# Gated experts run on sorted token-expert pairs, routed inside the attention before them

**Trace summary.** The page is one execution under the profiler, slowest core; times in us unless marked ns, Lnnn a source line. Parts: engine busy times, 40 slices in busy tenths (PEclk is TensorE's granted clock), DMA queues, the critical chain, the costliest instruction groups (busy, mean ns, idle before and its releaser), DMA issues.

```text
span 2177.5 us, 43127 instructions
## 1 busy us (share of the span) xinstructions
PE 1791.1 (82%) x14929; PEld 1359.4 (62%) x14929; DVE 1431.4 (66%) x3912; ACT 826.8 (38%) x1388; POOL 426.1 (20%) x530
## 2 busy tenths in 40 slices
PE   6997788879999979971881677768984999999998
PEld 3665355567888856661660434434663988888888
DVE  5775677767767658871333767777877766666764
ACT  2553234423333336630440322215651444444443
POOL 3321233300000023325005134433320000000000
PEclk9998799989999989975995978889996999999999
DMA  2030000000000000410212100000000000000000
GB/s 95 12 131 2 1 2 1 2 1 1 0 0 0 0 15 16 164 58 36 63 39 60 53 1 1 0 10 16 17 2 1 1 1 0 0 0 0 0 0 40
DMA packets 24623, 45.77 MB, mean 21 GB/s; under 512 B 2080, under 2 KB 17056, under 8 KB 23200
## 3 DMA queue, kind: packets, MB, share of 16 engines
q1 hardware_dynamic: 22432, 39.64, 5.2%
q0 software_dynamic: 2048, 4.20, 0.6%
HBM read 34.53 MB, written 9.31 MB: 20 GB/s over the span
## 4 chain that ended last, share of the span: by engine, by line
PE 53%; DVE 20%; issue 10%; DVEq 7%; ACT 4%; POOL 3%; POOLq 1%; DMA 1%; ACTq 0%; SPq 0%
PE psum L120 5%; PE psum L1932 4%; PE psum L122 4%; PE psum L121 4%; PE psum L1180 4%; PE psum L223 3%; PE psum L211 3%; PE psum L199 3%; PE psum L1921 3%; PE psum L193 2%; PE psum L250 2%; DVE psum L435 2%; DVEq L434 2%; DVE work L2013 2%; PE psum L1404 2%
## 5 line engine op out<-in xcount | busy, mean ns | idle before, releaser
L603 POOL TENSOR_TENSOR rstd<-veps,minus_half 128x4 f32<-128x4 f32 x70 | 70.9, 1012 | 1039.9 <-DVE veps L596 735.1
L1972 ACT ACTIVATE work<-psum 128x384 f32<-128x384 f32 (+1 forms) x192 | 102.8, 536 | 274.1 <-PE psum L122 267.2
L433 DVE TENSOR_REDUCE top<-psum 128x16 f32<-128x1024 f32 x128 | 156.1, 1220 | 53.6 <-PE psum L199 52.9
L1932 PE MATMUL psum<-arena_a,work 128*128 128x128 f32 x1408 | 189.2, 276 | 0.0
L366 ACT ACTIVATE work<-psum 128x1024 f32<-128x1024 f32 x128 | 131.4, 1026 | 147.8 <-DVE psum L435 147.0
L557 POOL TENSOR_SCALAR work<-work,const,zero 128x512 f32<-128x512 f32 x240 | 187.3, 801 | 0.0
L2013 DVE TENSOR_TENSOR work<-psum,work 128x384 f32<-128x384 f32 (+1 forms) x192 | 117.6, 612 | 99.8 <-PE psum L122 83.7
L359 ACT ACTIVATE work<-psum 128x512 f32<-128x512 f32 x256 | 138.8, 595 | 113.0 <-PE psum L211 112.7
L1932 PEld LDWEIGHTS psum<-arena_a,work 128*128 128x128 f32 x1408 | 172.9, 192 | 0.2 <-ACT work L1980 0.2
L120 PE MATMUL psum<-f_high,hx_high 128*128 128x448 f32 (+2 forms) x384 | 156.0, 406 | 20.4 <-DVEq L114 20.4
L435 DVE TENSOR_TENSOR psum<-psum,top 128x1024 f32<-128x1024 f32 x128 | 157.8, 1233 | 9.5
(11 more groups left out here) (303 smaller groups left out, 3538.9 us busy)
## 6 DMA issues: line engine op xcount, KB each, us to landing
work<-ctx_t_dram SPq DMA_DIRECT2D x32, 256.0 KB, 2.9
arena_b<-f_w_dram SPq DMA_DIRECT2D x2, 2048.0 KB, 11.6
arena_a<-f_w_dram SPq DMA_DIRECT2D x2, 2016.0 KB, 20.1
arena_a<-f_w_dram SPq DMA_DIRECT2D x2, 1536.0 KB, 10.2
work<-f_b_dram SPq DMA_DIRECT2D x1, 2560.0 KB, 10.7
X<-x_dram SPq DMA_DIRECT2D x1, 2048.0 KB, 12.5
work<-ctx_n_dram SPq DMA_DIRECT2D x8, 256.0 KB, 3.5
out_dram<-X SPq DMA_DIRECT2D x1, 2048.0 KB, 6.3
```

The costliest lines, as they stand in the source:

```text
L1932: last = pe.matmul(k.bank[6][:, 0:P], k.hid3T[n % 2][:, f * P:(f + 1) * P], self.chunks[n][1][:, f, :], start=(n == 0 and f == 0), stop=(n ...
```

**Old kernel.**

| | us |
|---|---|
| median of three runs (range) | 2181.46 (2180.83 to 2183.64) |
| the profiled execution, and its span | 2179.53, span 2177.5 |
| PE busy in the span | 1791.1 (82%) |
| DVE busy | 1431.4 (66%) |
| ACT busy | 826.8 (38%) |
| POOL busy | 426.1 (20%) |
| granted TensorE clock, mean of the span | 0.917 of full |
| f0 attention, from about 240 to | 444 |
| gated experts, from 444 to | 787 |
| x1 attention, from 787 to | 957 |

**Task.**

```python
x = x + tanh(g_xattn[0]) * L0_xattn(layernorm(x), ctx)
x = x + tanh(g_ffn[0]) * L0_ffn(layernorm(x))
x = x + tanh(g_xattn[1]) * L1_xattn(layernorm(x), ctx)
...
def L0_ffn(x):                       # E = 8, TOPK = 2, FFN = 256
    x = x + causal_rope_attention(rmsnorm(x, ln1_w)) @ wo.T
    h = rmsnorm(x, ln2_w).reshape(-1, 128)
    topw, topi = top_k(softmax(h @ gate_w.T), 2)
    topw = topw / topw.sum(-1, keepdims=True)
    out = 0
    for e in range(8):
        g = silu(h @ w13[e, :256].T) * (h @ w13[e, 256:].T)
        out += (g @ w2[e].T) * weight_of_expert_e_in_topk
    return x + out
```

**Change tried.** The dense gated experts go. In their place:

- A Router works inside f0, from its third group on: after each residual VectorE adds the block's input to x and takes the row statistics, ScalarE normalises, TensorE turns and makes logits and ranks, VectorE chooses two experts and computes places, and GpSimd writes each row (128 features and 8 weights, 136 floats) twice into the region of its expert in memory, with 64 indirect DMAs of 128 rows. The regions (8 of 4096 rows, and 128 more) are filled with zeros by 9 DMAs issued by ScalarE ahead of x0. The last groups are routed behind the end of f0.
- Pairs runs 71 tiles of 128 sorted pairs, each with one expert, in plain float32 (no split): read, turn, up product for 512 columns, Silu, multiply, two turns, two down products, multiply by the weight, store.
- In x1, GpSimd adds the results into x with 64 indirect gathers that add, two for each tile, before the statistics of its group; statistics move to the end of a group (position c == 3).
- In all attentions a TensorE wait is tied to the last reader of the shared PSUM bank, and the turn of the attention output moves from slot B to slot C of the third tile.

```diff
         def place(c, where, g, gp, first, last):
+            r = self.after
+            if r and (c, where) == (0, "A") and g >= 3:
+                pe.wait_ge(*self.read)
+                self.read = r.places(pe, g - 3, misc)
+            if r and (c, where) == (1, "C") and g >= 2:
+                pe.wait_ge(*self.read)
+                self.read = r.turn(pe, g - 2, misc)
+            if r and (c, where) == (2, "B") and g >= 2:
+                pe.wait_ge(*self.read)
+                self.read = r.logits(pe, g - 2, misc)
             what = self.misc.get((c, where))
             if what in ("aT", "wo"):
...
         def tail():
-            values(TILES - 1, 3, (GROUPS - 1) % 2, GROUPS - 1)
-            output("aT", GROUPS - 1, (GROUPS - 1) % 2, (s["X"], past["X"] + GROUPS - 1))
-            output("wo", GROUPS - 1, (GROUPS - 1) % 2, None)
+            r, end = self.after, GROUPS - 1
+            values(TILES - 1, 3, end % 2, end)
+            output("aT", end, end % 2)
+            if r:
+                r.places(pe, end - 2, k.bank[0])
+            output("wo", end, end % 2)
+            if r:
+                first = r.turn(pe, end - 1, k.bank[1])
+                kept = r.logits(pe, end - 1, k.bank[2])
+                r.places(pe, end - 1, k.bank[3])
+                pe.wait_ge(*first)
+                r.turn(pe, end, k.bank[1])
+                pe.wait_ge(*kept)
+                r.logits(pe, end, k.bank[2])
+                pe.wait_ge(r.s["r_rank"], r.past["r_rank"] + end - 1)
+                r.places(pe, end, k.bank[0])
...
         def stats(n):
+            if self.arrive:
+                dve.wait_ge(s[f"a_two{n}"], past[f"a_two{n}"] + 16 * TPG)
             layer_stats(dve, k, n, s["stats"])
...
+                r = self.after
+                if r and c == 0 and g >= 3:
+                    r.weigh(dve, g - 3)
+                    r.place(dve, g - 3)
+                if r and c == 3 and g >= 2:
+                    r.choose(dve, g - 2)
                 if c == 3 and not first:
                     residual(g - 1)
-                if c == 1 and not last:
+                    if r:
+                        settle(g - 1)
+                if c == (3 if self.arrive else 1) and g + 2 < GROUPS:
                     stats(g + 2)
-                if c == 2 and not last:
+                if c == 2 and g + 2 < GROUPS and not self.arrive:
                     normalise(g + 2)
+                if c == 0 and not first and not last and self.arrive:
+                    normalise(g + 1)
+        def settle(p):
+            if self.rope:
+                dve.drain()
+                at = slice(p * TPG, (p + 1) * TPG)
+                dve.scalar_tensor_tensor(out=k.X[:, at, :], in0=k.XH[:, at, :], scalar=k.gates[:, 4:5], in1=k.X[:, at, :],
+                                         op0=ALU.mult, op1=ALU.add)
+            self.after.statistics(dve, p)
...
+        def arrivals(n, i):
+            r = self.arrive
+            done = f"a_two{n}" if i else f"a_one{n}"
+            if i:
+                pool.wait_ge(s[f"a_one{n}"], past[f"a_one{n}"] + 16 * TPG)
+            for t in range(n * TPG, (n + 1) * TPG):
+                at = k.back.bitcast(I32)[:, 2 * t + i:2 * t + i + 1]
+                pool.indirect_dma_start(k.X[:, t, :], None, k.results_dram, bass.IndirectOffsetOnAxis(at, 0),
+                                        compute_op=ALU.add).then_inc(s[done], 16)
         def prologue():
+            if self.arrive:
+                arrivals(0, 0)
+                block_keys(0, 0, range(HB // 2))
+                arrivals(0, 1)
+                arrivals(1, 0)
             layer_rstd(pool, k, 0, s, past, self.rope)
-            block_keys(0, 0, range(HB // 2))
+            if self.arrive:
+                arrivals(1, 1)
+            else:
+                block_keys(0, 0, range(HB // 2))
             layer_rstd(pool, k, 1, s, past, self.rope)
         def body(g, gp, first, last):
+            r = self.after
+            if r and g >= 2:
+                r.rstd(pool, g - 2)
             if not last:
                 block_keys(g + 1, 1 - gp, range(HB))
+            if g + 2 < GROUPS:
+                if self.arrive:
+                    arrivals(g + 2, 0)
+                    arrivals(g + 2, 1)
                 layer_rstd(pool, k, g + 2, s, past, self.rope)
-        run_unrolled(prologue, body, lambda: None)
+            if r and g >= 3:
+                r.scatter(pool, g - 3)
+        def tail():
+            r, end = self.after, GROUPS - 1
+            if r:
+                r.rstd(pool, end - 1)
+                r.rstd(pool, end)
+                for m in (end - 2, end - 1, end):
+                    r.scatter(pool, m)
...
+ROW = D + E0
+REGION = B * S
+PAIR_TILES = 2 * TILES + E0 - 1
...
+    def turn(self, pe, m, bank):
+        s, past = self.s, self.past
+        pe.wait_ge(s["r_xn"], past["r_xn"] + m + 1)
+        for c in range(TPG):
+            last = pe.transpose(bank[:, c * P:(c + 1) * P], self.rows(m * TPG + c)[:, 0:D], CONST(self.k.const, "ident"))
+        last.then_inc(s["r_lnT"], 1)
+        return s["r_hT"], past["r_hT"] + m + 1
...
+    def places(self, pe, m, bank):
+        s, past = self.s, self.past
+        both, ones, n = self.at("both"), self.table("ones"), TPG * E0
+        if m == 0:
+            pe.wait_ge(s["r_tables"], past["r_tables"] + 16)
+        pe.wait_ge(s["r_mark"], past["r_mark"] + m + 1)
+        pe.matmul(bank[:, 0:n], self.table("before"), both, start=True, stop=False)
+        for c in range(TPG - 1):
+            pe.matmul(bank[:, (c + 1) * E0:n], ones,
+                      both[:, c * E0:(c + 1) * E0].unsqueeze(1).broadcast_to([P, TPG - 1 - c, E0]), start=False, stop=False)
+        pe.matmul(bank[:, 0:n], ones, self.earlier(m).unsqueeze(1).broadcast_to(self.eight), start=False, stop=True)\
+            .then_inc(s["r_place"], 1)
+        return s["r_rank"], past["r_rank"] + m + 1
...
+    def normalise(self, act, m):
+        k, s, past = self.k, self.s, self.past
+        act.wait_ge(s["r_rstd"], past["r_rstd"] + m + 1)
+        if m >= self.RING:
+            i = m % self.RING
+            act.wait_ge(s[f"r_sent{i}"], past[f"r_sent{i}"] + 16 * TPG * self.picks * (m // self.RING))
+        for c in range(TPG):
+            t = m * TPG + c
+            if self.kind == "f0":
...
+    def choose(self, dve, m):
+        k, s, past = self.k, self.s, self.past
+        lg, a, marks, best = self.by_tile("lg"), self.by_tile("a"), self.marks(m), self.at("best")
+        first = self.table("first").unsqueeze(1).broadcast_to(self.eight)
+        dve.wait_ge(s["r_kept"], past["r_kept"] + m + 1)
+        if self.kind == "f1":
+            dve.tensor_tensor(lg, lg, ROWS(k.rows, "switch_b").unsqueeze(1).broadcast_to(self.eight), ALU.add)
+        dve.drain()
+        for i in range(self.picks):
+            top = best[:, i * TPG:(i + 1) * TPG]
+            dve.tensor_reduce(top, lg, AX_X, ALU.max)
+            dve.drain()
+            dve.tensor_tensor(a, lg, top.unsqueeze(2).broadcast_to(self.eight), ALU.is_equal)
+            dve.drain()
+            dve.tensor_tensor(a, a, first, ALU.mult)
+            dve.drain()
+            dve.tensor_reduce(self.at("peak"), a, AX_X, ALU.max)
+            dve.drain()
+            dve.tensor_tensor(marks[:, :, i, :], a, self.at("peak").unsqueeze(2).broadcast_to(self.eight), ALU.is_equal)
+            if i + 1 < self.picks:
+                dve.drain()
+                dve.scalar_tensor_tensor(out=lg, in0=marks[:, :, i, :], scalar=SENT, in1=lg, op0=ALU.mult, op1=ALU.add)
+            dve.drain()
+        both = self.by_tile("both")
+        if self.picks == 2:
+            dve.tensor_tensor(self.at("ex")[:, 0:TPG], best[:, TPG:2 * TPG], best[:, 0:TPG], ALU.subtract)\
+                .then_inc(s["r_e"], 1)
...
+    def scatter(self, pool, m):
+        k, s, past = self.k, self.s, self.past
+        if m == 0:
+            pool.wait_ge(k.s_emptied, 16 * k.regions)
+        pool.wait_ge(s["r_slot"], past["r_slot"] + m + 1)
+        slot = self.at("slot").bitcast(I32)
+        for c in range(TPG):
+            for i in range(self.picks):
+                at = (m * TPG + c) * self.picks + i
+                pool.indirect_dma_start(k.region_dram, bass.IndirectOffsetOnAxis(slot[:, at:at + 1], 0),
+                                        self.rows(m * TPG + c), None).then_inc(s[f"r_sent{m % self.RING}"], 16)
...
+class Pairs:
...
+        def turn(j):
+            pe.wait_ge(s[f"p_in{j % self.READ}"], past[f"p_in{j % self.READ}"] + 16 * (j // self.READ + 1))
+            at_least(pe, s["p_xT"], j - 1, past["p_xT"])
+            pe.transpose(k.bank[j % 2][:, 0:P], self.row(j)[:, 0:D], ident).then_inc(s["p_xTp"], 1)
+        def up(j, e):
+            pe.wait_ge(s["p_xT"], past["p_xT"] + j + 1)
+            at_least(pe, s["p_hid"], j - 1, past["p_hid"])
+            pe.matmul(k.bank[2 + j % 2], self.at(f"xT{j % 2}"), up_w[:, bass.ds(e * 2 * F0, 2 * F0)],
```

(153 more changed lines are left out.)

601 lines of the change are left out of this document (307 added, 294 removed).

**Forecast.** Dense experts were taken as bound by TensorE, their pair-tile replacement by ScalarE and VectorE. Minus 343, plus 138, 17, 38, 30, 5 and 60 is minus 55: 2126 us, 8 times in 10 between 2065 and 2180.

**After the run.** New time over old: 1.0402, so slower.

The changed kernel takes 2269.48 us (2267.24 to 2272.95) against 2181.81 us: a ratio of 1.0402, with a 95% interval from 1.0386 to 1.0417. It is slower by 88 us, where 2126 us was forecast.

What follows compares the result with a forecast made beforehand.

Steps and rivals of the forecast that it cites:

- The pair tile takes about 1.95 us: Pair loop: ScalarE and VectorE hold a tile at about 1.95 us, TensorE needing about 1.65; 71 tiles take 138 us.
- Zeroing 17.9 MB beside x0's loads costs 5 us: x0: filling the regions with zeros beside the loads adds 5 us.
- f0 loses 30 us in its loop and 38 behind it: f0: small VectorE steps in the loop add 30 us; routing that no attention hides adds about 38.
- The 8 us of small VectorE steps for each group: Inside f0: VectorE, busy 147.91 of 204 us, gets some 8 us of small steps a group, plus 30 in all.
- x1 loses 60 us: x1: gathers, landings, statistics, keys and next group's start queue in series on GpSimd; about 26 us a group, plus 60.
- the plain price: x1: eight gathers were taken to add 10 us a group, with two landings some 4.
- The rest does not move: All parts outside x0, f0 with its routing, the experts and x1: forecast change 0 us.
- The strongest way to the other side: Pair tiles at 2.6 us and f0 and x1 losing another 20 each give 2215 us; slower overall had chance 0.11.
- a slow pair loop: Pair loop: each tile takes 2.6 us, bound by the dynamic reads or the chain between engines.
- the routing behind f0: Behind f0: 24 of 64 indirect writes at 1.27 us each, about 38 us with the first choice.
- 20 us more each for f0 and x1: f0 and x1: each loses another 20 us, part of the case that ends at 2215 us.

**Why the prediction was wrong.**

It forecast 2126 us, a gain of 55, and the kernel takes 2269.5 us, a loss of 88. Its range (2065 to 2180) does not hold the time.

**The main cause.** The trade that the change makes is good by itself: pair tiles of 154 us stand in for dense experts of 342. The 188 us so gained, and 90 us more by the profiled spans, are spent in the parts around them, where routing, zeroing and adding were thought to fit beside attention: 56 us in x0, 119 in f0, 96.5 in x1, 7 in the rest. By the runs and traces, work was put into the chain that already set the length of its part, on engines that work in order: with the zero fills moved to another engine's queue the kernel took 48 us less, with x1's gathers left out 53 less, with x1's statistics and normalising back in their old places as well another 36, and with the choice and the weights left out of f0's routing 39.

- *The pair tile takes about 1.95 us, since it is the Switch tile with half the turns and down products, held by the chain through ScalarE and VectorE.* Right: 1.9 us in the loop, and 154 us for the part, where 155 was forecast.
- *Zeroing 17.9 MB beside x0's loads costs 5 us.* Wrong, and the term most off: 56. It was counted as traffic that shares the DMA engines, and the issue was not counted. Eight DMAs of 2.2 MB and a small one held ScalarE's sequencer for 60 us before its first activation. The trace before had the sign: four such fills of 2.56 MB held SyncE for 7.2 us, which for 17.9 MB comes to 50 (an estimate by bytes). With the same fills issued by SyncE behind x0's loads, x0 was back at 206.8 us and the kernel took 2221.4 us, 48 less.
- *f0 loses 30 us in its loop and 38 behind it.* The second is right: 38.6 us follow the last residual. The first was mis-sized: 80. The 8 us of small VectorE steps for each group were right as busy time (222.8 us in f0 with all of its routing against 161.3), but only 30 us were counted for the loop, as if VectorE's idle share (27% in the window that the prediction read, 32% over all of f0) took up the rest. That idle time is waiting in the same chain: a group went from 26 to 38 us. TensorE's busy time in f0 rose by 48 us as well, by ranks, turns and logits and by a lower granted clock (0.79 against 0.90 over the same part), and some of VectorE's steps took 0.64 to 0.71 us for 0.2 beside GpSimd's key masks. With the choice and the weights left out, f0 and its routing took 315 us instead of 357, and a group 31; with weights and places moved behind the third tile the kernel took 10 us less.
- *x1 loses 60 us, since eight gathers for each group stand in series on GpSimd, and a group takes 26 us.* The mechanism was half of it and the size short: 96.5, with groups of 27 to 31 us and one of 41. By runs that take one thing away after another: without gathers x1 took 216.0 us, 50.6 less; with statistics and normalising back at their old places as well 183.9, 32.1 less; 13.8 stay. So a third of the loss is the late place, measured without gathers: the normalised rows come only when TensorE needs them, and VectorE makes them just when GpSimd masks keys, in 3.0 us for 1.11. TensorE's waits for normalised rows, added up over the kernel, follow: 90 us as changed, 57 with plain gathers, 43 with none, 12.5 with the old places as well. And plain gathers instead of adding ones (1.25 us from start to start against 1.86) already gave 34.7 us of the 50.6, 14 of them in a single group in which weights were loaded. The prediction had taken the plain price, and no trace before showed an adding gather.
- *The rest does not move.* Nearly: +6.8 us. In x3 a group takes 19.5 us and took 18.5. It runs the same VectorE and GpSimd work; what differs is the attention output's turn in a later slot and the waits on the shared bank. Which of the two it is was not tried.

The step that failed was the same one three times: a cost was summed as busy time of an engine or of the DMA queues, and the chain into which it was put was not followed. The strongest way to the other side was named as a slow pair loop (2.6 us a tile); that loop and the routing behind f0 were what held. It also named 20 us more each for f0 and x1, the right direction; they took 51 and 36 more than forecast.

The slow VectorE steps beside GpSimd's work have a page that bears on them: the Trainium skill (SBUF - State Buffer, section "SBUF: two separate sides") says that the two engines share a pair of SBUF ports as an exclusive lock, which the first to start holds for its whole instruction while the other blocks, if VectorE's instruction is in a two-port mode or has two inputs in SBUF. The trace agrees: four normalising steps take 3.03 us beside the key masks and 1.11 without, so 0.76 each, which is what one of GpSimd's instructions takes (6.09 us for eight).

What stays open: how the 77 us left in f0 with the choice and weights gone split between ranks, statistics, residual work and the 24 writes behind the loop (30 us of issue by the trace, of which no run took any away). Of the 14 us left in x1 the trace puts 8 in its start, where GpSimd's first power stands behind key masks, and 5 in a longer group; no run took either away.

**What to carry to other kernels.**

Work that is moved "beside" another part costs nothing only if the engine that does it is not waiting for the same chain; busy shares of 70% do not show that, the chain of waits does. Before a bulk DMA is put on a compute engine's queue, ask how long its issue holds the engine: put it on a queue that nobody waits for, and behind what is needed soon. When a producer is moved later (here statistics, to make room for gathers), price the new distance to its consumer in a run of its own, since it can cost nearly as much as the work that it makes room for (32 us against 51 here). And before a gain of some us is put down to an edit, look whether it lies where the edit acts: the unchanged start of f0 differed by 6 us from trace to trace.

**What the runs showed of the hardware.**

- Nine DMAs of up to 2.2 MB from one source, in rows of 544 bytes, held the issuing sequencer for 60 us on ScalarE and 74 us on SyncE, with 7.7 us per DMA on ScalarE (17.9 MB in 60 us, 298 GB/s, near the 285 GB/s at which the transfers ran). The bytes alone do not make it so: four weight loads of 8.3 MB together, issued at 942 in the changed kernel, held SyncE for 2.1 us. Whether it is the number of rows was not tried.
- An indirect gather of 128 rows of 512 bytes took 1.55 us of GpSimd when it adds into SBUF and 0.95 when it copies (medians of 64).
- With 8.3 MB of weights in flight, GpSimd's wait for four adding gathers was 10.3 us (1.0 to 3.1 in the other groups) and VectorE's for the next four 14.7 (1.1 to 7.9 in the others, the first apart); for plain ones they were 2.1 and 1.4 us beside the same loads. Why the adding ones suffer so much more was not tried. The Trainium skill (DMA: Bandwidth & Descriptors, section "SDMA does more than copy") says that each DMA engine has small compute units in the data stream; no run here shows whether they are the reason.
- Some VectorE steps on 4 to 64 columns took 0.64 to 0.71 us instead of about 0.2 while GpSimd worked on 512 columns; others between them kept their 0.17 and 0.22.
